# Row maxima: split first by GpSimd, turned once in bf16 one slot later, placed by one transfer

## The edit

GpSimd now splits the negated maxima as they lie, on 128 partitions and 16 columns, before they are turned. TensorE turns the three parts at once by one bf16 matmul with a bf16 identity, which gives 48 rows of 128. VectorE copies them, and one transfer writes the three rows of Qs. The turn is issued behind the first search and score tile of the slot after the one in which it stood (for the first unit in the slot in which it stood; for the last, at the end of the next slot, ahead of the gate matmuls in the same bank). ScalarE makes the bf16 identity once and no longer copies the turned maxima.

```diff
@@ -101,6 +100,9 @@
 
     _, _, tiles, first = MAXIMA[m]
     return first + tiles * UNIT // QT
+
+
+TURNED_IN = {steps_end(m) + 1 if m else UNIT: m for m in range(len(MAXIMA))}
 
 
 def attended(slot):
...
@@ -210,6 +210,8 @@
     for slot in range(UNIT, ALL):
         for i in range(HG):
             order.append(("search", searched(slot) + i))
+            if i == 0 and slot in TURNED_IN:
+                order.append(("max", TURNED_IN[slot]))
             if i == 2:
                 order += at.get(slot, ())
...
@@ -285,8 +287,9 @@
         MR = HG * QT
         hm = [sb(f"hm{i}", [P, HG, QT, HALVES]) for i in range(2)]
         negm = [sb(f"negm{i}", [P, MR]) for i in range(2)]
-        mts = sb("mts", [MR, P])
-        mparts = sb("mparts", [MR, PARTS, P], BF16)
+        negm_parts = sb("negm_parts", [P, PARTS, MR], BF16)
+        mparts = sb("mparts", [PARTS * MR, P], BF16)
...
@@ -475,10 +479,8 @@
 
                 u, tile, tiles, _ = MAXIMA[m]
                 b, half, g = unit(u)
-                for k in range(PARTS):
-                    sp.wait_ge(mparts_ready, PARTS * m + k + 1)
-                    sp.dma_start(Qs[PAIRS + k:PAIRS + k + 1, b, half, g, :, tile * P:(tile + tiles) * P],
-                                 mparts[0:HG * tiles, k, :]).then_inc(mrow_in[m % 2], 16)
+                sp.wait_ge(max_out, m + 1)
+                sp.dma_start(Qs[PAIRS:ROWS, b, half, g, :, tile * P:(tile + tiles) * P], mparts[:]).then_inc(mrow_in[m % 2], 16)
 
...
@@ -649,8 +653,8 @@
                     wait(pe, misc_out, number[job])
                     if job in RING_PLACE:
                         ring_free(job)
-                    elif job == ("max", NUNITS - 1):
-                        left_by(last_in_ring(MISC))
+                    elif job == ("gate", 0):
+                        left_by(("max", NUNITS - 1))
...
@@ -748,10 +752,15 @@
                               start=True, stop=True).then_inc(second_mm, 1)
 
                 def max_(m):
-                    rows = HG * MAXIMA[m][2]
-                    pe.wait_ge(negm_ready, m + 1)
-                    turn("max", m)
-                    pe.transpose(ps[0:rows, bank_of("max", m), 0:P], negm[m % 2][:, 0:rows], identity[:]).then_inc(misc_ready, 1)
+                    if m == 0:
+                        pe.wait_ge(identity_b_set, 1)
+                    pe.wait_ge(mparts_ready, PARTS * (m + 1))
+                    if ("max", m) in RING_PLACE:
+                        ring_free(("max", m))
+                    else:
+                        left_by(last_in_ring(MISC))
+                    pe.matmul(ps[0:PARTS * MR, bank_of("max", m), 0:P], negm_parts[:].rearrange("p k r -> p (k r)"),
+                              identity_b[:], start=True, stop=True).then_inc(max_turned, 1)
 
...
@@ -957,10 +966,11 @@
                         if j:
                             for step in products_in(slot):
                                 prob_v(step, j)
+                        if slot in TURNED_IN and j == (0 if slot < ALL else HG - 1):
+                            max_(TURNED_IN[slot])
                         if j == (2 if slot < ALL else HG - 1):
                             do_jobs(slot)
                         if (slot, j) == (UNIT, 2):
-                            do_jobs(FIRST_MAX)
                             select_q(SELECT_SETS[1])
...
@@ -1079,17 +1089,11 @@
                     nc.scalar.copy(qkf[:, which, half * HALF:(half + 1) * HALF], ps[0:C, SECOND_BANKS[i], :]).then_inc(
                         second_out, 1)
 
-                def max_(m):
-                    rows = HG * MAXIMA[m][2]
-                    left("max", m)
-                    wait(act, mparts_ready, PARTS * m)
-                    nc.scalar.copy(mts[0:rows], ps[0:rows, bank_of("max", m), 0:P]).then_inc(misc_out, 1)
...
@@ -1129,6 +1133,9 @@
                 act.wait_ge(gn_out, 1)
                 nc.scalar.activation(xn[:, 0, HALF:N], X[:, 0, HALF:N], ACT.Identity, bias=bi[:, 0:1],
                                      scale=sc[:, 0:1]).then_inc(xn_first[1], 1)
+                if mixing:
+                    act.wait_ge(w_first, 16 * len(FIRST_WEIGHTS))
+                    nc.scalar.copy(identity_b[:], identity[:]).then_inc(identity_b_set, 1)
                 act.wait_ge(pad_mm, 1)
...
@@ -1310,6 +1316,13 @@
                     nc.vector.tensor_tensor_reduce(out=tile_, in0=ps[:, HALF_BANKS[n % RING], :], in1=tile_, scale=1.0,
                                                    scalar=LEAST, op0=ALU.add, op1=ALU.max,
                                                    accum_out=hm[0][:, j, qt, 0:1]).then_inc(max_done, 1)
+
+                def turned(m):
+
+                    dve.wait_ge(max_turned, m + 1)
+                    if m:
+                        dve.wait_ge(mrow_in[(m - 1) % 2], 16 * ((m - 1) // 2 + 1))
+                    nc.vector.tensor_copy(mparts[:], ps[0:PARTS * MR, bank_of("max", m), 0:P]).then_inc(max_out, 1)
 
...
 
@@ -1466,14 +1479,18 @@
                             dve.wait_ge(mx_ready, n + 1)
                             nc.vector.tensor_reduce(hm[u % 2][:, h, qt, kh:kh + 1], ps[:, bank_of("search", n), :],
                                                     AX.X, ALU.max).then_inc(max_done, 1)
+                            if i == 0 and slot in TURNED_IN:
+                                turned(TURNED_IN[slot])
                         if slot + 1 == steps_end(m):
                             dve.wait_ge(max_done, searched(slot + 1))
                             if m >= 2:
 
-                                dve.wait_ge(misc_ready, number["max", m - 2] + 1)
+                                dve.wait_ge(mparts_ready, PARTS * (m - 1))
                             nc.vector.tensor_reduce(
                                 negm[m % 2][:, 0:HG * tiles].rearrange("p (h t) -> p h t", h=HG),
                                 hm[u % 2][:, :, tile:tile + tiles, :], AX.X, ALU.max, negate=True).then_inc(negm_ready, 1)
+                    elif slot in TURNED_IN:
+                        turned(TURNED_IN[slot])
                     do_jobs(slot)
...
@@ -1593,12 +1610,9 @@
                 first_parts = [q_parts, 0]
 
                 def split_max(m):
-                    rows = HG * MAXIMA[m][2]
-                    pool.wait_ge(misc_out, number["max", m] + 1)
-                    if m:
-
-                        pool.wait_ge(mrow_in[(m - 1) % 2], 16 * PARTS * ((m - 1) // 2 + 1))
-                    split([mparts[0:rows, i, :] for i in range(PARTS)], mts[0:rows], max_parts)
+                    pool.wait_ge(negm_ready, m + 1)
+                    wait(pool, max_turned, m)
+                    split([negm_parts[:, i] for i in range(PARTS)], negm[m % 2][:], max_parts)
 
```

More of the change, by code:

```diff
@@ L76 @@
 SELECT_ORDER = tuple(tile for tiles in SELECT_SETS for tile in tiles)
-FIRST_MAX = UNIT - 0.5
 WARM_AT = (5, 8, 11, 14)
@@ L177, in misc_jobs @@
         put(FIRST_MEANS + 2 * r, "mean", r)
-    for m in range(len(MAXIMA)):
-        put(steps_end(m) if m else FIRST_MAX, "max", m)
     for i in range(2):
@@ L287, in attention_mixture_kernel @@
         negm = [sb(f"negm{i}", [P, MR]) for i in range(2)]
-        mts = sb("mts", [MR, P])
-        mparts = sb("mparts", [MR, PARTS, P], BF16)
+        negm_parts = sb("negm_parts", [P, PARTS, MR], BF16)
+        mparts = sb("mparts", [PARTS * MR, P], BF16)
+        identity_b = sb("identity_b", [P, P], BF16)
         identity = sb("identity", [P, P])
@@ L380, in attention_mixture_kernel @@
         mx_ready, max_done, negm_ready = sem("mx_ready"), sem("max_done"), sem("negm_ready")
-        mparts_ready = sem("mparts_ready")
+        mparts_ready, max_turned, max_out = sem("mparts_ready"), sem("max_turned"), sem("max_out")
+        identity_b_set = fixed("identity_b_set")
         mrow_in = [sem(f"mrow_in{i}") for i in range(2)]
@@ L633, in left_by @@
                         pe.wait_ge(max_done, user[1] + 1)
+                    elif user[0] == "max":
+                        pe.wait_ge(max_out, user[1] + 1)
                     else:
@@ L642, in ring_free @@
                     elif SEARCH_RING[p] == MISC:
-                        pe.wait_ge(misc_out, number["max", 0] + 1)
+                        pe.wait_ge(misc_out, number["v", 0, 1] + 1)
                     else:
@@ L834, in count @@
                     mm.then_inc(misc_ready, 1)
-                does = {"mean": mean, "v": v, "max": max_, "proj": proj, "den": den_,
+                does = {"mean": mean, "v": v, "proj": proj, "den": den_,
                         "inverse den": inverse_den, "gate": gate, "hidden": hidden, "spread": spread,
@@ L864, in score_t @@
                     if a == first and j == 0:
-                        pe.wait_ge(mrow_in[m % 2], 16 * PARTS * (m // 2 + 1))
+                        pe.wait_ge(mrow_in[m % 2], 16 * (m // 2 + 1))
                         k_arrived(b, g, range(HG))
@@ L1090, in spread @@
```

(2 more changed lines are left out.)

## The program it belongs to

```python
xt = x.reshape(b, c, n).transpose(0, 2, 1)
qkv = jnp.einsum('bnc,oc->bno', xt, w_qkv)
qkv = qkv.reshape(b, n, 3, NUM_HEADS, HEAD_DIM).transpose(2, 0, 3, 1, 4)
q, k, v = (qkv[0], qkv[1], qkv[2])
attn = jnp.einsum('bhnd,bhmd->bhnm', q, k) * SCALE
attn = jax.nn.softmax(attn, axis=-1)
out = jnp.einsum('bhnm,bhmd->bhnd', attn, v)
...
x = x + _L0_conv_ref(_gn(x), ...)
x = x + _L1_conv_ref(_gn(x), ...)
```

## Baseline

| what | value |
|---|---|
| time, median of 3 runs | 256.71 us (256.56 to 257.36) |
| the profiled execution: its time | 257.17 us |
| its span on the slowest core (core 2) | 255.4 us |
| spans of the 8 cores | 253.1 to 255.4 us |
| granted TensorE clock | 0.992 to 0.999 of full speed |
| TensorE busy (share of the span) | 242.4 us (95%) |
| VectorE busy | 191.2 us (75%) |
| ScalarE busy | 164.8 us (65%) |
| GpSimd busy | 54.9 us (22%) |
| chain that ended last | TensorE 84%, VectorE 10%, DMA 2% |

### Its profile

The page is one execution under the profiler, slowest core; times in us unless marked ns, Lnnn a source line. Parts: engine busy times, 40 slices in busy tenths (PEclk is TensorE's granted clock), DMA queues, the critical chain, the costliest instruction groups (busy, mean ns, idle before and its releaser), DMA issues.

```text
span 255.4 us, 3828 instructions; the slowest of 8 cores (253.1 to 255.4 us)
## 1 busy us (share of the span) xinstructions
PE 242.4 (95%) x1311; PEld 88.2 (35%) x1314; DVE 191.2 (75%) x408; ACT 164.8 (65%) x336; POOL 54.9 (22%) x75
## 2 busy tenths in 40 slices
PE   5899999999999999999999999999999999998981
PEld 1344533323443333323233332333333332234550
DVE  3768687998778999879898987999894243546772
ACT  2576668776767877767767776676877666722520
POOL 6168129939202000300200040001003100000300
PEclk9999999999999999999999999999999799999999
DMA  5525523404830541000000010000001000000202
GB/s 111 119 32 84 140 39 67 116 26 119 228 119 2 161 123 40 8 3 0 1 4 3 6 40 3 0 0 3 6 0 47 1 0 0 3 0 0 62 4 69
DMA packets 8237, 11.40 MB, mean 45 GB/s; under 512 B 3660, under 2 KB 5260, under 8 KB 7924
## 3 DMA queue, kind: packets, MB, share of 16 engines
q1 hardware_dynamic: 7744, 10.98, 17.5%
q10 hardware_dynamic: 468, 0.12, 0.3%
HBM read 7.16 MB, written 2.51 MB: 38 GB/s over the span
## 4 chain that ended last, share of the span: by engine, by line
PE 84%; DVE 10%; DMA 2%; issue 2%; ACT 1%; SPq 0%; DVEq 0%; ACTq 0%
PE ps L916 23%; PE ps L877 21%; PE ps L892 20%; PE ps L821 3%; DVE hm L1467 3%; PE ps L689 3%; PE ps L792 2%; PE ps L696 2%; PE ps L761 2%; DMA X<-in_x 2%; PE ps L747 1%; PE ps L785 1%; PE ps L673 1%; PE ps L736 1%; PE ps L714 1%
## 5 line engine op out<-in xcount | busy, mean ns | idle before, releaser
L1179 ACT ACTIVATE probs<-ps 128x512 f32<-128x512 f32 x256 | 131.0, 610 | 44.9 <-PE ps L877 44.9
L1467 DVE TENSOR_REDUCE hm<-ps 128x1 f32<-128x512 f32 x224 | 137.7, 680 | 22.2 <-PE ps L892 21.9
L877 PE MATMUL ps<-Qs,Ks 111*128 111x512 bf16 x256 | 92.7, 384 | 0.0
L892 PE MATMUL ps<-Ks,Qs 108*128 108x512 bf16 x224 | 84.4, 382 | 0.9 <-DVE X L1319 0.6
L916 PE MATMUL ps<-probs,V 128*32 128x512 f32 x512 | 62.6, 604 | 0.0
L892 PEld LDWEIGHTS ps<-Ks,Qs 108*128 108x128 bf16 x224 | 21.7, 98 | 52.7 <-DVE hm L1467 31.2
L877 PEld LDWEIGHTS ps<-Qs,Ks 111*128 111x128 bf16 x256 | 25.0, 98 | 33.5 <-ACT probs L1179 14.3
L1585 POOL TENSOR_TENSOR mparts<-mts,ones 16x128 bf16<-16x128 f32 x16 | 6.2, 389 | 129.4 <-ACT mts L1086 128.8
L916 PEld LDWEIGHTS ps<-probs,V 128*32 128x32 f32 x512 | 13.2, 110 | 30.4 <-ACT probs L1179 15.7
L1310 DVE CUSTOM_DVE_ANT_0 probs<-ps,probs 128x512 f32<-128x512 f32 x16 | 10.5, 689 | 3.2 <-PE ps L696 2.5
L1345 DVE TENSOR_SCALAR parts_all<-ps,b_sb 128x512 f32<-128x512 f32 x6 | 4.5, 750 | 9.4 <-PE ps L792 9.4
(11 more groups left out here) (136 smaller groups left out, 177.9 us busy)
## 6 DMA issues: line engine op xcount, KB each, us to landing
Qs<-q_scratch SPq DMA_DIRECT2D x18, 144.0 KB
Ks<-k_scratch SPq DMA_DIRECT2D x6, 288.0 KB
Ks<-parts_all SPq DMA_DIRECT2D x16, 72.0 KB
q_scratch<-parts_all SPq DMA_DIRECT2D x3, 288.0 KB, 8.3
X<-in_x SPq DMA_DIRECT2D x4, 192.0 KB, 4.7
den<-r_scratch SPq DMA_DIRECT2D x3, 256.0 KB
Ks<-k_first_scratch SPq DMA_DIRECT2D x2, 288.0 KB
k_scratch<-parts_all SPq DMA_DIRECT2D x3, 192.0 KB, 2.5
```

Of the source, the lines that this page charges most:

```text
L877: mm = pe.matmul(ps[:, bank, n * queries:(n + 1) * queries], Ks[0:ROWS, b, g, j, kt * P:(kt + 1) * P], Qs[0:ROWS, b, half, g, j, tile * P: ...
L892: pe.matmul(ps[:, bank_of("search", m), :], Qs[0:PAIRS, b, half, g, h, qt * P:(qt + 1) * P], Ks[0:PAIRS, b, g, h, kh * HALF:(kh + 1) * HAL ...
L1179: nc.scalar.activation(probs[:, a % PROB_BUFS, j, :], ps[:, SCORE_BANKS[HG * a + j], :], ACT.Exp, scale=SCALE).then_inc(exp_done, 1)
L1467: nc.vector.tensor_reduce(hm[u % 2][:, h, qt, kh:kh + 1], ps[:, bank_of("search", n), :], AX.X, ALU.max).then_inc(max_done, 1)
```

## Forecast, written ahead of the run

TensorE was taken to set the pace, joined by VectorE when the four-bank ring is one bank short. 256.7 us plus 0.4 for six pairs and 0.2 at the end, rounded down a little, gave 257.2 us; range 256.0 to 258.3.

## On the chip

The edit cost 1.2% of the run time.

The changed kernel takes 259.7 us (median of 5 runs, 259.6 to 260.03); the kernel before takes 256.71 us beside it (256.48 to 257.84). The ratio is 1.0118, with a 95% interval of 1.010 to 1.0135: 1.2% slower, about 3.0 us. Against 17 later executions of the kernel before (median 256.38 us) the difference is 3.3 us. Two executions in which some cores had a far lower mean clock (295.61 us for the kernel before, 272.19 us in an experiment) are left out of all comparisons.

A forecast was written before the change was run, and what follows sets the result against it.

The forecast's parts named there:

- the price of the last turn's new place: At the end, directly ahead of the gate matmuls in the same bank: TensorE waits about 0.4 us; net end +0.2 us.
- the eighth search goes some 0.1 us later, so the pair with a turn becomes some 6.07 us, +0.4 us in all: In regular pairs of slots with a turn: 6.01 us grows by 0.06 us, six times.
- VectorE's fifth reduction: In a pair with a turn: the eighth search needs this reduction, ending near 80.15, so it goes at about 80.25.
- the place in the ring: The turn keeps one place among four banks, now just ahead of the burst, delaying the eighth search; +0.4 us over six pairs.
- TensorE waits about 0.4 us for VectorE's copy: At the end, last turn directly ahead of the gate matmuls at 196.74, sharing their bank: about 0.4 us of waiting.
- the 0.24 us wait for the placed maxima shrinks: At the end, at 199.84: this wait shrinks against the 0.4 us copy wait, leaving net +0.2 us.
- recover some of it: A shorter bf16 turn may win back some added time, so the sum was rounded down a little to 257.2 us.
- GpSimd's operations on 16 columns: Split ahead of the turn: nearer 187 ns than 389 ns each, about 1.1 us with hand-overs, just done when TensorE comes.
- the slower end that the forecast named: GpSimd's four operations stay at 0.39 to 0.42 us, split late, each pair loses 0.3 us more: 258.8 us.
- VectorE's copy in the pairs: In pairs with a turn: about 0.2 us, falling into the burst where VectorE has run dry, costing nothing.
- ScalarE's lost copy and the single transfer: ScalarE loses a copy it could afford; one transfer in place of three lands early enough.
- the start does not change: At the start of the kernel: no change expected.

## Review

### Why the prediction was wrong

The forecast was 257.2 us, no change within 0.3%; measured were 259.7 us.

The main cause, which the forecast lacked, is the clock. The forecast put the price of the last turn's new place, directly ahead of the gate matmuls, at TensorE's wait alone, and its sum has no term for the clock. With the last turn there, TensorE pauses for VectorE's copy and then runs sixteen matmuls of 4 columns; on 6 of 8 cores its granted clock then fell from 2.4 to 1.2 GHz for 3.4 us, 1.8 to 2.6 us after the gate had begun, and each such core lost 1.69 us (27.17 against 25.48 us from gate to last exponential). Before, 1 core of 8 did so. The pause alone, added to the kernel before, made 8 of 8 cores of the profiled execution lose the clock (45 of 56 over seven executions, against at most 11 of 128) and the time 258.75 us against 256.38 us. The row that could have warned stood on the page before: a slice of 7 among the 9s, on core 2. I took it for background; it showed that a core can lose the clock in this stretch even without the pause. The Trainium skill, "TensorE: Matmul & The Clock Gate", Part 1, says that the gate judges recent activity in windows that run freely and do not start with the kernel. By that rule cores with the same work may fare differently; the trace agrees, as core 6 and core 7, compared at the same point of the work, had TensorE busy 2.96 of 3.38 us alike and only core 6 fell.

The step "the eighth search goes some 0.1 us later, so the pair with a turn becomes some 6.07 us, +0.4 us in all" had the right mechanism and too small a size, by a slip in the working. The eighth search of the pair does wait for VectorE's fifth reduction. The forecast put it at 80.25, which is 3.79 us into the pair, and 3.77 were measured; but in the kernel before it stood at 80.09, so by the forecast's own figure it goes 0.16 us later and not 0.1. The 0.16 was then cut again, to 0.06 for the pair, without a reason given. Nothing swallowed it: the burst moved from 4.15 to 4.31 us into the pair, and the pair grew by 0.16 us, to 6.17 us. The six pairs grew by 0.95 us together. With the old turn only moved to the new place the pairs were the same 6.17 us and the time rose to 257.79 us against 256.38 (0.45% by the ratio of the runs beside each other), so this part is the place in the ring and nothing of the new form.

The step "TensorE waits about 0.4 us for VectorE's copy" ahead of the gate was right as a wait (0.42 us idle), but the turn itself, 0.24 us, now stands on the path too and was left out: the gate starts 0.66 us behind the turn. The step "the 0.24 us wait for the placed maxima shrinks" was false. The profile put that idle time down to the transfer; the same 0.24 us stood at the same place under no engine's name on another core of the kernel before, and after the change on a core that kept the clock, and from gate to last exponential such cores gained 0.03 us. It was not the transfer that the weight load had waited for. Nor did the shorter turn "recover some of it", for which the sum was rounded down: at the same place both forms give the same pairs.

Right were: GpSimd's operations on 16 columns took 0.22 us, and the split was not on the path (with one operation instead of four the pairs did not move), so the slower end that the forecast named, a late split and 0.3 us more for each pair, did not come; VectorE's copy in the pairs falls into the burst and costs nothing; in the pairs ScalarE's lost copy and the single transfer bring nothing; and the start does not change, 15.62 us from the first search to the first burst in both.

The parts add up: 0.95 us for the place in the ring, 0.61 us for the last turn ahead of the gate, 1.69 us for the clock on a late core make 3.25 us; 3.0 us were measured beside the kernel before and 3.3 us against its later runs. Why the late cores (first burst at 45.4 us or later), which set the time, are hit most surely is open.

### What to carry to other kernels

Look for slices of the clock row that already dip on one core of eight. Here such a slice lay behind a stretch of matmuls with few columns, and 0.6 us of new waiting ahead of that stretch cost 2.1 to 2.4 us; whether the same pause elsewhere would do so was not run. Since the slowest core is the metric, a penalty that strikes only some cores is paid in nearly every execution once late cores are among them, and sparing early cores gains nothing. Where buffers are taken in turn by several kinds of work, the place of a small job in the order decides whose release the next large ones wait for; moving it towards a burst on the critical engine can cost more than a cheaper form of it brings, and at the new place here the cheaper form brought nothing. An idle time put down to one releaser is worth its length only if nothing else ends just as late; an idle that stands unchanged when that releaser's work is cut, or on another core without its name, is not that releaser's.

### What the runs showed of the hardware

GpSimd's time for these small operations goes by the columns and not by the elements: 2048 elements took 0.39 to 0.42 us as 16 x 128 and 0.22 us as 128 x 16. The stretch at half clock near 200 us had the same length, 3.41 us, on every core that had one, in all kernels. It came 1.8 to 3.4 us behind the start of the gate matmuls, whose sixteen take 1.8 us from their first start to that of the next wide matmul: the clock falls at the end of the thin stretch or on the work behind it. In the profiles of the four kernels in which a turn or the small matmul and VectorE's copy stand just ahead of the gate matmuls or of two score tiles and the gate, all 13 late cores (first burst at 45.4 us or later) lost the clock there, and 10 of 19 early ones; in the two kernels without it 1 of 6 late cores and 1 of 10 early ones did.
